# A fused attention and windowed-attention block: both value products behind all four query and key products, and new orders on four engines

## The chip, the cores and the metric

The kernel runs on the 8 cores of one Trainium2 chip. Each core works on 2 of the 16 sequences alone and nothing is exchanged. The metric is the device time of the slowest core in microseconds.

## What is computed

Every sequence has 256 tokens of 128 numbers, all float32. A modulation of a condition vector scales and shifts two layernorms and gates two results. The first part is causal attention of 16 heads; the second is two layers of attention in a window of 64 tokens with 8 heads, followed by a gated feed-forward. The part that the change touches is the start of a layer:

```
mod = (_silu(L0_c) @ L0_wmod).reshape(...)          # sa, ca, ga, sb, cb, gb
x = x + ga * causal_attention(layernorm(x) * (1 + ca) + sa)
h = layernorm(x) * (1 + cb) + sb
for l in range(2):
    qkv = shift_token(h) @ wqkv[l]                  # q, k, v: 8 heads of 64
    q, k = l2norm(q) * qs, l2norm(k) * ks           # over each head
    q, k = rotary_xpos(q, k)
    h = h + local_attention(q, k, v) @ wo[l]
    t = layernorm(shift_token(h)) @ w1[l] + b1[l]   # two halves: a, g
    h = h + (a * gelu(g)) @ w2[l] + b2[l]
x = x + gb * h
```

## The kernel before, in words

Everything stays in SBUF; weights come in once at the start. Two sequences, s = 0 ("a" in the order strings) and s = 1 ("b"), run as two interleaved chains, so that one fills the waits of the other. Each engine's program is made of generators: `scores`, `turns` (transposes of the probabilities, L465), `contexts` (L485 and L505), `exps`, `maxima`, `keeps` (copies of transposed probabilities), and one `sequence` per s, which walks through start, values, enter and, for each layer l, `qkv` and `mlp`. The table `ORDER` holds one string per engine; each letter advances one generator by one step. So the order of instructions on an engine is written out by hand, letter by letter, and an engine runs it strictly in that order: an instruction whose semaphore is not there holds all that stand behind it.

At the start of a layer, `qkv(s, l)` on TensorE (PE) makes six products of 128x512 (L601): query and key halves n = 0 to 3 (`qk`) and values of token tiles t = 0, 1 (`v`). They alternate between two PSUM banks for each s, D0 and D1, chosen by `QB` for `qk` and `VB` for `v`. ScalarE (ACT) squares each query or key product (L754) and copies it to `raw` (L755), which releases the bank (semaphore `l_raw`), and copies each value product to `vl` (L759, semaphore `l_v_sb`). VectorE (DVE) sums the squares by head (L959, `sum`), bounds them (L965, `bound`, semaphore `l_max`); ACT takes logarithm and exponential (L766, L768, `norm`), DVE refines (L972 to L977, `refine`) and multiplies by the rotary tables (L990 and L273); GpSimd (POOL) scales the keys (L391). PE then transposes and adds the two halves back into D0 and D1 (L627, L628, `rot`); the first two of these must wait until the last products have left the banks. ACT copies to `qkT` (L776), the scores follow (L449), DVE masks them and takes maxima (L863), ACT exponentiates (L687). `warm` (L410) puts extra bf16 matmuls in PE's stream at fixed places; 12 stand ahead of the first transposition of s = 1 in layer 1.

In `mlp`, the projection (L584) is followed by a residual add and a shift on DVE (L1001, L922, L923), the layernorm (PE L514, ACT L712, PE L522, ACT L716 and L718, DVE L908 and L916), six w1 products (L646), gelu on ACT (L787, with a table load ahead), products with the other half on DVE (L1020), w2 (L652), and the reload of the exp table (L789).

Of the kernel before, what the change touches and what calls it, by code (L numbers as in the profile page):

```python
# [30 lines left out]
NT = T // P  # L31
# [14 lines left out]
NU = 2 * NT  # L46
# [34 lines left out]
def evac_by_vector(i):  # L81
# [3 lines left out]

ORDER = {
    "pe": (
        "aaaasaasatatastbtbtvtbbtstbtbtstvtbtbtstvtaaatvtstaaataatatasvtaataatatvtabtavtbabtsbbtbatavstbbbtbv"
        "tbbatbvbaaabaabbbaasababaastatatvatavbbbbababaabbsbaabbbsbbtbbbbbbtsvbtbtstvtaaaavtabatbvaabbabbaabb"
        "bbabb"),  # L90
    "act": (
        "aaaaaaeeeaeekeaeebebkeebbbcbekbeeeeekcbeeecekeeeceeekaaecaaaakeaeaaceeaackaeaaecebbebbbbbbaabbbbaaeb"
        "beeaeaaaaababaaabbeaaebbbbbbbebbbeebebeeaaaabbbb"),
    "dve": (
        "aaammmmarmmarmmkarmkmrkmbmkrbkmkmrmmkbmrkmkrmmkmkrbmrkmmrkmkmrmkamrkarmmkaxakaxxaxkmamrkkaxaxxraxkmk"
        "mkrrmkbmrkbrckbykbbycbbayybbyayybymaaamramrkmrakxrkacaxkxacbxxaaaxbxxambmbbrbrmbybybyybbmbkbyyybyrkm"
        "rmrckkrmkcmrkarckkaacbaababbbbab"),
    "pool": (
        "nnnnnlnnnllnnnlnnnaaaannaaaannnnbbbbbbbbnnnnaaaaaaaannbbbbbbbnbnnnnn"),
}  # L100


# [51 lines left out]
def build(nc, xT_in, wmod_in, qk_in, wv_in, wo_a_in, wqkv_in, qks_in, wo_l_in, w1_in, w2_in, cols_in,  # L154
          masks_in, lnmats_in, tables_in, out):
    with ExitStack() as ctx:
# [243 lines left out]
        def _(pe):  # L400
            mm = nc.tensor.matmul

            def need(name, s, k):
                pe.wait_ge(S[name][s], k)

            def warm(n, dst=ps_v[:, 0:T]):


                for _ in range(n):
                    mm(dst, ones[:, 0:P], ones[:], start=True, stop=True)  # L410
# [185 lines left out]
            def qkv(s, l):  # L596
                need("sh", s, 2 + 4 * l)
                pe.wait_ge(L["w_qkv"], 16)

                def product(t, c, bank):  # L600
                    return mm(bank[s], hs[s][:, t * P:(t + 1) * P], w_qkv[:, l, c * UW:(c + 1) * UW], start=True, stop=True)  # L601

                def qk(n):
                    if n >= 2:
                        need("l_raw", s, l * NU + (1, 3)[n - 2])
                    product(n % NT, n // NT, DB[QB[n]]).then_inc(S["l_qk"][s], 1)

                def v(t):
                    need("l_raw", s, l * NU + 2)
                    if t:  # L610
                        need("l_v_sb", s, l * NT + t)
                    product(t, 2, DB[VB[t]]).then_inc(S["l_v"][s], 1)

                for step, n in ((qk, 0), (qk, 1), (qk, 2), (v, 0), (qk, 3), (v, 1)):
                    step(n)
                    yield
                for n in range(NU):
                    k = l * NU + n
                    if n < 2:
                        need(*(("l_v_sb", s, (l + 1) * NT) if n else ("l_raw", s, (l + 1) * NU)))  # L620
                    else:
                        need("l_qkT", s, k - 1)
                    warm(WARM_ROTARY.get((s, l, n), 0), DB[n % 2][s][:, 0:T])
                    need("l_rawk", s, 2 * k + 2)
                    for j in range(HL // 2):
                        cols = slice(j * P, (j + 1) * P)
                        mm(DB[n % 2][s][:, cols], rot1[s][:, n, cols], ident, start=j == 0, stop=False, is_transpose=True)  # L627
                        last = mm(DB[n % 2][s][:, cols], rot2[s][:, n, cols], ident, start=False, stop=j == HL // 2 - 1,  # L628
                                  is_transpose=True)
                    last.then_inc(S["l_qkT_ps"][s], 1)  # L630
                    yield

            def mlp(s, l):
# [16 lines left out]
                for c in range(NHC):  # L650
# [5 lines left out]

            follow("pe", s=scores(), t=turns(), v=contexts(),
                   a=sequence(0, start, values, enter, qkv, mlp), b=sequence(1, start, values, enter, qkv, mlp))

        @block.scalar  # L660
        def _(act):
# [8 lines left out]
            def need(name, s, k):  # L670
                act.wait_ge(S[name][s], k)
# [75 lines left out]
            def qkv(s, l):  # L747
                def qk(n):

                    k = l * NU + n  # L750
                    need("l_qk", s, k + 1)
                    if n >= 2:
                        need("l_ss", s, k - 1)
                    A(squares[s][:, n % 2, :], DB[QB[n]][s], ACT.Square).then_inc(S["l_sq"][s], 1)  # L754
                    A(raw[s][:, n, :], DB[QB[n]][s], ACT.Copy).then_inc(S["l_raw"][s], 1)  # L755

                def v(t):
                    need("l_v", s, l * NT + t + 1)
                    A(vl[s][:, t, :], DB[VB[t]][s], ACT.Copy).then_inc(S["l_v_sb"][s], 1)  # L759

                def norm(g):

                    n = 2 * l + g
                    of = slice(g * NT, (g + 1) * NT)
                    need("l_max", s, n + 1)
                    A(rn[s][:, of, :], ss[s][:, of, :], ACT.Ln, scale=LN_SCALE).then_inc(S["l_rn"][s], 1)  # L766
                    need("l_rn", s, 2 * n + 1)
                    A(rn[s][:, of, :], rn[s][:, of, :], ACT.Exp, scale=-0.5, bias=bias[:, 1:2]).then_inc(S["l_rn"][s], 1)  # L768

                for step, n in ((qk, 0), (qk, 1), (qk, 2), (norm, 0), (v, 0), (qk, 3), (v, 1), (norm, 1)):  # L770
                    step(n)
                    yield
                for n in range(NU):
                    need("l_qkT_ps", s, l * NU + n + 1)
                    g, t = n // NT, n % NT
                    A(qkT[s][:, :, 2 * g:2 * g + 2, t * P:(t + 1) * P],  # L776
                      DB[n % 2][s].rearrange("p (a h t) -> p a h t", a=2, t=P), ACT.Copy).then_inc(S["l_qkT"][s], 1)
                    yield

            def mlp(s, l):  # L780
# [3 lines left out]
                for c in range(NHC):  # L784
# [309 lines left out]
```

## Time and profile before

| | us |
|---|---|
| median of 3 runs | 174.34 (174.22 to 174.53) |
| the profiled execution's own time | 174.26 |
| its span, slowest core (core 7) | 172.5 |
| spans of all cores | 171.6 to 172.5 |
| PE busy in the span | 159.6 |
| DVE busy | 130.4 |
| ACT busy | 126.3 |
| POOL busy | 67.2 |

The span runs from the first to the last instruction of the core. Busy time is that in which an engine executes; a wait on a semaphore is idle. The times below are of core 7, in microseconds from the start of its span. A matmul's busy time is modelled to the end of its pipeline, so consecutive matmuls overlap; what a group costs PE is the distance between starts.

### The profile page before, as it was taken

To read this page: it belongs to the slowest core of one execution; us is meant where nothing else is said; L and a number is where in the kernel's file an instruction comes from. 1 tells how busy PE (TensorE), PEld (TensorE's weight loads), DVE (VectorE), ACT (ScalarE), POOL (GpSimd) and SP (SyncE) were. 2 spreads that over 40 slices of the span, in tenths; PEclk is the share of its full clock that TensorE was granted. 3 is DMA by queue.
4 is the path that set the end of the run, shared out by engine and by line. 5 is a ranking of instruction groups with operands and counts; after the bars stand their busy time and mean duration, and the time that the engine had idled before them with its cause. 6 is when DMAs were issued, how large, how long until landed. Compare 5 with 4: busy or idle time off the path is not lost.

```text
span 172.5 us, 4025 instructions; the slowest of 8 cores (171.6 to 172.5 us)
## 1 busy us (share of the span) xinstructions
PE 159.6 (93%) x1343; PEld 110.7 (64%) x1343; DVE 130.4 (76%) x497; ACT 126.3 (73%) x406; POOL 67.2 (39%) x98
## 2 busy tenths in 40 slices
PE   7998999999999999978989999999999977999893
PEld 5884465657763578855647776657763766777582
DVE  0368888875859989497989778969669996866463
ACT  2469998998967993856748979537989968453853
POOL 0004648497833639233052434151530566240000
PEclk9999999999999999999999999999999999999999
DMA  4899910000000020000002000002000200000001
GB/s 99 248 335 312 296 73 0 0 4 0 6 0 0 4 65 0 4 2 0 0 0 62 2 4 0 0 2 65 2 0 0 61 4 0 4 0 2 4 0 61
DMA packets 3252, 7.41 MB, mean 43 GB/s; under 512 B 544, under 2 KB 1696, under 8 KB 3104
## 3 DMA queue, kind: packets, MB, share of 16 engines
q1 hardware_dynamic: 2800, 6.63, 12.7%
q10 hardware_dynamic: 432, 0.53, 1.3%
q8 instruction: 11, 0.18, 0.4%
q14 instruction: 9, 0.07, 0.1%
HBM read 5.84 MB, written 0.26 MB: 35 GB/s over the span
## 4 chain that ended last, share of the span: by engine, by line
PE 63%; ACT 16%; DVE 15%; issue 2%; POOL 2%; DVEq 0%; ACTq 0%
PE ps_d L601 9%; PE ps_t L465 9%; PE ps_v L485 7%; PE ps_d L584 6%; PE ps_v L410 4%; ACT prob_local L687 4%; PE ps_s L433 3%; PE ps_d L567 3%; PE ps_v L505 3%; PE ps_s L449 3%; PE ps_d L646 3%; PE ps_d L522 2%; DVE probT L883 2%; DVE prob_local L863 2%; ACT L789 2%
## 5 line engine op out<-in xcount | busy, mean ns | idle before, releaser
L374 POOL TENSOR_TENSOR prob_causal<-prob_causal,inv_causal 128x256 f32<-128x256 f32 (+1 forms) x32 | 25.7, 826 | 29.1 <-DVE inv_causal L890 29.0
L391 POOL TENSOR_TENSOR rot<-rot,rn 128x256 f32<-128x256 f32 x32 | 20.7, 674 | 31.0 <-DVE rn L977 27.4
L687 ACT ACTIVATE prob_local<-prob_local,nmx_local 128x128 f32<-128x128 f32 x64 | 24.8, 391 | 8.9 <-DVE nmx_local L863 8.9
L883 DVE COPY probT<-ps_t 128x384 f32<-128x384 f32 (+1 forms) x40 | 24.2, 605 | 7.1 <-PE ps_t L465 6.9
L679 ACT ACTIVATE prob_causal<-prob_causal,nmx_causal 128x128 f32<-128x128 f32 x64 | 28.2, 446 | 0.8 <-DVE nmx_causal L848 0.8
L380 POOL TENSOR_TENSOR prob_local<-prob_local,inv_local 128x512 f32<-128x512 f32 x16 | 16.6, 1039 | 25.9 <-DVE inv_local L894 25.9
L601 PE MATMUL ps_d<-w_qkv,hs 128*128 128x512 f32 x48 | 24.8, 616 | 0.8 <-DVE hs L915 0.6
L863 DVE CUSTOM_DVE_ANT_0 prob_local<-ps_s,masks,rn 128x128 f32<-128x128 f32 x64 | 18.5, 347 | 3.7 <-PE ps_s L449 3.6
L465 PEld LDWEIGHTS ps_t<-tables,prob_causal 128*128 128x128 f32 x96 | 10.5, 140 | 11.7 <-DVE probT L883 5.9
L465 PE MATMUL ps_t<-tables,prob_causal 128*128 128x128 f32 x96 | 16.8, 284 | 1.1 <-DVE probT L883 0.5
L754 ACT ACTIVATE squares<-ps_d 128x512 f32<-128x512 f32 x16 | 9.5, 595 | 10.2 <-PE ps_d L601 10.2
L627 PE MATMUL ps_d<-tables,rot 128*128 128x128 f32 x64 | 14.7, 275 | 0.0
L628 PE MATMUL ps_d<-tables,rot 128*128 128x128 f32 x64 | 14.7, 272 | 0.0
L646 PE MATMUL ps_d<-hT,w 128*128 128x256 f32 x42 | 11.0, 393 | 1.6 <-ACT rot L787 1.3
L679 ACT ACTIVATION_READ_ACCUMULATOR prob_causal<-prob_causal,nmx_causal 128x1 f32 x64 | 12.3, 192 | 0.0
L485 PE MATMUL ps_v<-probT,rot 128*64 128x256 f32 (+1 forms) x128 | 12.2, 332 | 0.0
L687 ACT ACTIVATION_READ_ACCUMULATOR prob_local<-prob_local,nmx_local 128x1 f32 x64 | 12.1, 189 | 0.0
L601 PEld LDWEIGHTS ps_d<-w_qkv,hs 128*128 128x128 f32 x48 | 7.7, 189 | 6.2 <-ACT raw L755 2.4
L848 DVE CUSTOM_DVE_ANT_0 prob_causal<-ps_s,masks 128x128 f32<-128x128 f32 (+1 forms) x32 | 9.8, 352 | 2.4 <-PE ps_d L433 2.2
L959 DVE TENSOR_REDUCE ss<-squares 128x8 f32<-128x512 f32 x16 | 10.8, 680 | 0.3
L273 DVE TENSOR_TENSOR rot<-raw,table 128x512 f32<-128x512 f32 x16 | 10.9, 684 | 0.0
L990 DVE TENSOR_TENSOR rot<-raw,table 128x512 f32<-128x512 f32 x16 | 10.9, 683 | 0.0
(124 smaller groups left out, 349.3 us busy)
## 6 DMA issues: line engine op xcount, KB each, us to landing
w_qkv<-in_wqkv SPq DMA_DIRECT2D x1, 1536.0 KB, 11.9
vl<-vl SPq DMA_DIRECT2D x8, 128.0 KB, 2.4
w<-in_w SPq DMA_DIRECT2D x1, 768.0 KB, 14.3
w_v<-in_wv SPq DMA_DIRECT2D x1, 512.0 KB, 7.5
w_oa<-in_wo_a SPq DMA_DIRECT2D x1, 512.0 KB, 7.4
w_ol<-in_wo_l SPq DMA_DIRECT2D x1, 512.0 KB, 13.2
w<-in_w SPq DMA_DIRECT2D x1, 384.0 KB, 14.8
tables<-in_tables SPq DMA_DIRECT2D x1, 320.0 KB, 8.2
```

Source lines behind the costliest of these rows:

```text
L374: last = nc.gpsimd.tensor_tensor(p, p, inv[0][:, two, t:t + 1].broadcast_to(p.shape), ALU.mult)
L380: nc.gpsimd.tensor_tensor(p, p, inv[1][:, i % NR[1], :].rearrange("p (w b) -> p w b", b=1).broadcast_to(p.shape), ALU.mult).then_inc(norme ...
L391: nc.gpsimd.tensor_tensor(scaled, scaled, rn[s][:, n, HL // 2:].rearrange("p (h b) -> p h b", b=1).broadcast_to(scaled.shape), ALU.mult).t ...
L465: last = nc.tensor.transpose(ps_t[:, b * P:(b + 1) * P], prob[m][:, i % NR[m], b * P:(b + 1) * P], ident)
L485: last = mm(ps_v[j * DV:(j + 1) * DV, cols], V[s][:, t, v:v + DV], probT[0][:, (c * QUAD + h) % NPT[0], of], start=t == 0, stop=t == 1)
L601: return mm(bank[s], hs[s][:, t * P:(t + 1) * P], w_qkv[:, l, c * UW:(c + 1) * UW], start=True, stop=True)
L627: mm(DB[n % 2][s][:, cols], rot1[s][:, n, cols], ident, start=j == 0, stop=False, is_transpose=True)
L646: last = mm(place, w_1[:, l, g, c * P:(c + 1) * P], hT[s][:], start=True, stop=True)
L679: A(p[:, cols], p[:, cols], ACT.Exp, scale=-1.0, bias=nmx[0][:, slot, t:t + 1], accum_out=sums[0][:, slot, t:t + 1]).then_inc(exped, 1)
L687: A(p[:, cols], p[:, cols], ACT.Exp, scale=-1.0, bias=nmx[1][:, slot, b:b + 1], accum_out=sums[1][:, slot, b:b + 1]).then_inc(exped, 1)
L863: last = V_.tensor_tensor_reduce(out=prob[1][:, slot, b * P:(b + 1) * P], in0=ps_s[:, j, p * T + t * P:p * T + (t + 1) * P], in1=mask_loca ...
L883: V_.tensor_copy(probT[m][:, i % NPT[m], :], ps_t[:, 0:n]).then_inc(kept, 1)
```

## The change

In each layer's `qkv` the steps on PE were qk0, qk1, qk2, v0, qk3, v1 and are now qk0, qk1, qk2, qk3, v0, v1, in banks D0, D1, D0, D1, D0, D1. The wait of qk3 is now for the release of qk1's bank, and v0 and v1 wait for the copies of qk2 and qk3. On ACT the steps were qk0, qk1, qk2, norm0, v0, qk3, v1, norm1 and are now qk0, qk1, norm0, qk2, qk3, norm1, v0, v1. The first transposition waits for the copy of v0, the second for that of v1. The four order strings are written anew: the same number of every letter, in other places. Work, sizes and warm matmuls stay as they were.

```diff
-        QB, VB = [0, 1, 0, 0], [1, 1]
+        QB, VB = [0, 1, 0, 1], [0, 1]
...
                 def qk(n):
                     if n >= 2:
-                        need("l_raw", s, l * NU + (1, 3)[n - 2])
+                        need("l_raw", s, l * NU + n - 1)
                     product(n % NT, n // NT, DB[QB[n]]).then_inc(S["l_qk"][s], 1)
 
                 def v(t):
-                    need("l_raw", s, l * NU + 2)
-                    if t:
-                        need("l_v_sb", s, l * NT + t)
+                    need("l_raw", s, l * NU + t + 3)
                     product(t, 2, DB[VB[t]]).then_inc(S["l_v"][s], 1)
 
-                for step, n in ((qk, 0), (qk, 1), (qk, 2), (v, 0), (qk, 3), (v, 1)):
+                for step, n in ((qk, 0), (qk, 1), (qk, 2), (qk, 3), (v, 0), (v, 1)):
...
                     if n < 2:
-                        need(*(("l_v_sb", s, (l + 1) * NT) if n else ("l_raw", s, (l + 1) * NU)))
+                        need("l_v_sb", s, l * NT + n + 1)
...
-                for step, n in ((qk, 0), (qk, 1), (qk, 2), (norm, 0), (v, 0), (qk, 3), (v, 1), (norm, 1)):
+                for step, n in ((qk, 0), (qk, 1), (norm, 0), (qk, 2), (qk, 3), (norm, 1), (v, 0), (v, 1)):
...
     "act": (
...
-        "beeaeaaaaababaaabbeaaebbbbbbbebbbeebebeeaaaabbbb"),
+        "aaeeaeaaaabaabaabbeebbabbabbbbebbeebbeeeaaababbb"),
```

The rows of the order have the line numbers of their own kernel, those of the changed one are 2 lower from L603 on. First, ACT in layer 1 of s = 1, from the third product on; `squares` and `raw` belong to a `qk` step, the two `rn` rows to a `norm` step, `vl` to a `v` step. Before:

```order
L754 ACTIVATE squares<-ps_d 128x512 [waits l_ss1,l_qk1]
L755 ACTIVATE raw<-ps_d 128x512
L766 ACTIVATE rn<-ss 128x16 [waits l_max1]
L768 ACTIVATE rn<-rn,bias 128x16 [waits l_rn1]
L759 ACTIVATE vl<-ps_d 128x512 [waits l_v1]
L754 ACTIVATE squares<-ps_d 128x512 [waits l_ss1,l_qk1]
L755 ACTIVATE raw<-ps_d 128x512
L759 ACTIVATE vl<-ps_d 128x512 [waits l_v1]
```

And now, at the same place:

```order
L774 ACTIVATE qkT<-ps_d 128x2x2x128 [waits l_qkT_ps0]
L764 ACTIVATE rn<-ss 128x16 [waits l_max1]
L766 ACTIVATE rn<-rn,bias 128x16 [waits l_rn1]
L752 ACTIVATE squares<-ps_d 128x512 [waits l_ss1,l_qk1]
L753 ACTIVATE raw<-ps_d 128x512
L774 ACTIVATE qkT<-ps_d 128x2x2x128 [waits l_qkT_ps0]
L752 ACTIVATE squares<-ps_d 128x512 [waits l_ss1,l_qk1]
L753 ACTIVATE raw<-ps_d 128x512
L764 ACTIVATE rn<-ss 128x16 [waits l_max1]
L766 ACTIVATE rn<-rn,bias 128x16 [waits l_rn1]
L757 ACTIVATE vl<-ps_d 128x512 [waits l_v1] x2
```

Both `norm` steps stand ahead of both value copies, the second norm directly ahead of them; the other sequence's `qkT` copies have come between.

Second, ACT after the first gelu (layer 0 of s = 0). Before:

```order
L787 ACT_TABLE_LOAD [waits w1_ps0]
L787 ACTIVATE rot<-ps_d,cols 128x256 [waits w1_ps0] x3
L789 ACT_TABLE_LOAD
L687 ACTIVATE prob_local,sums_local<-prob_local,nmx_local 128x128 [waits maxed]
L687 ACTIVATE prob_local,sums_local<-prob_local,nmx_local 128x128 x3
L776 ACTIVATE qkT<-ps_d 128x2x2x128 [waits l_qkT_ps1] x2
```

And now:

```order
L785 ACT_TABLE_LOAD [waits w1_ps0]
L785 ACTIVATE rot<-ps_d,cols 128x256 [waits w1_ps0] x3
L685 ACT_TABLE_LOAD
L685 ACTIVATE prob_local,sums_local<-prob_local,nmx_local 128x128 [waits maxed]
L685 ACTIVATE prob_local,sums_local<-prob_local,nmx_local 128x128 x3
L774 ACTIVATE qkT<-ps_d 128x2x2x128 [waits l_qkT_ps1] x2
L787 ACT_TABLE_LOAD
```

The exponentials and two `qkT` copies have moved ahead of the reload written in the kernel, and the compiler has put a load of its own ahead of the exponentials: three table loads stand where two stood.

Third, PE near the end, where s = 0 is in its last feed-forward and s = 1 finishes its last attention (L505 are contexts, L584 projections of s = 1, L646 the w1 products of s = 0, L514 the layernorm of s = 1). Before:

```order
L584 MATMUL ps_d<-ctxT,w_ol 128x256
L505 MATMUL ps_v<-probT,vl 64x128 x2
L505 MATMUL ps_v<-probT,vl 64x64 x4
L505 MATMUL ps_v<-probT,vl 64x128 x2
L505 MATMUL ps_v<-probT,vl 64x64 x4
L646 MATMUL ps_d<-hT,w 128x256 x4
L584 MATMUL ps_d<-ctxT,w_ol 128x256 x2
L646 MATMUL ps_d<-hT,w 128x256 x2
L514 MATMUL ps_d<-hs,lnmats 128x256
```

And now:

```order
L584 MATMUL ps_d<-ctxT,w_ol 128x256 x2
L505 MATMUL ps_v<-probT,vl 64x128 x2
L505 MATMUL ps_v<-probT,vl 64x64 x4
L505 MATMUL ps_v<-probT,vl 64x128 x2
L505 MATMUL ps_v<-probT,vl 64x64 x4
L644 MATMUL ps_d<-hT,w 128x256 x2
L584 MATMUL ps_d<-ctxT,w_ol 128x256 x2
L644 MATMUL ps_d<-hT,w 128x256 x2
L514 MATMUL ps_d<-hs,lnmats 128x256
L644 MATMUL ps_d<-hT,w 128x256 x2
```

The last two projections of s = 1 now stand behind one w1 step of s = 0 instead of two, and its layernorm ahead of the last w1 step. On DVE the copy of the last context (L901) now stands ahead of the two rows that prepare the rest of s = 0 (L1010, L1013), which went behind the residual add of s = 1 (L1001); on ACT the last square of s = 1 (L712) now stands ahead of the reload L789.

## Rows read from the trace of the kernel before

**Rows 1.** The page, busy time of each engine

```profile
PE 159.6 (93%) x1343; PEld 110.7 (64%) x1343; DVE 130.4 (76%) x497; ACT 126.3 (73%) x406; POOL 67.2 (39%) x98
```

**Rows 2.** The page, chain that ended last, by engine

```profile
PE 63%; ACT 16%; DVE 15%; issue 2%; POOL 2%; DVEq 0%; ACTq 0%
```

**Rows 3.** Stages: length, busy PE, PEld, DVE, ACT, POOL, clock, DMA

```profile
0.00:45.00 45.00, 42.63 (x338) 28.42 (x339) 30.48 (x155) 35.74 (x132) 21.73 (x40) 1.00 0.43 131
45.00:73.00 28.00, 27.77 (x233) 18.62 (x235) 22.97 (x85) 21.71 (x72) 14.53 (x20) 1.00 0.05 11
...
128.00:149.00 21.00, 18.46 (x193) 12.40 (x190) 18.23 (x72) 15.56 (x56) 10.04 (x13) 1.00 0.06 14
```

**Rows 4.** Who waited for whom: us in total, times, longest

```profile
ACT squares L754 <- PE ps_d L601: 10.2, 10, 3.2
...
PEld ps_d L601 <- ACT raw L755: 2.4, 3, 1.0
```

**Rows 5.** Timeline, end of the causal part: start, us, instruction [idle before]

```profile
73.27 0.58 ACT L705 ACTIVATE ctxT<-ps_v 128x512 f32<-128x512 f32 x1
...
74.11 1.03 PE L584 MATMUL ps_d<-ctxT,w_oa 128*128 128x256 f32 x4
75.97 0.70 PE L514 MATMUL ps_d<-x1T,lnmats 128*128 128x256 f32 x2 [0.84 <-DVE x1T L950]
```

**Rows 6.** Timeline of ACT behind the first gelu

```profile
96.55 1.28 ACT L789 ACT_TABLE_LOAD   x1
97.85 0.40 ACT L687 ACTIVATE prob_local<-prob_local,nmx_local 128x128 f32<-128x128 f32 x1
...
102.90 0.40 ACT L687 ACTIVATE prob_local<-prob_local,nmx_local 128x128 f32<-128x128 f32 x1 [0.90 <-DVE nmx_local L863]
```

**Rows 7.** Timeline of ACT, layer 1 of s = 1

```profile
132.47 0.22 ACT L766 ACTIVATE rn<-ss 128x16 f32<-128x16 f32 x1
...
133.79 0.60 ACT L754 ACTIVATE squares<-ps_d 128x512 f32<-128x512 f32 x1 [0.29 <-PE ps_d L601]
134.29 0.59 ACT L755 ACTIVATE raw<-ps_d 128x512 f32<-128x512 f32 x1
134.78 0.60 ACT L759 ACTIVATE vl<-ps_d 128x512 f32<-128x512 f32 x1
```

**Rows 8.** Timeline of DVE, the same stretch

```profile
128.59 0.35 DVE L863 CUSTOM_DVE_ANT_0 prob_local<-ps_s,masks,rn 128x128 f32<-128x128 f32 x1
...
129.82 0.69 DVE L959 TENSOR_REDUCE ss<-squares 128x8 f32<-128x512 f32 x1
...
140.53 0.34 DVE L863 CUSTOM_DVE_ANT_0 prob_local<-ps_s,masks,rn 128x128 f32<-128x128 f32 x1
```

**Rows 9.** Timeline of PE, the same stretch

```profile
132.63 2.12 PE L601 MATMUL ps_d<-w_qkv,hs 128*128 128x512 f32 x4 [0.20 <-ACT raw L755]
134.93 1.48 PE L410 MATMUL ps_d<-ones 128*128 128x256 bf16 x12 [0.19 <-ACT raw L755]
```

**Rows 10.** Timeline of PE near the end

```profile
156.94 1.99 PE L646 MATMUL ps_d<-hT,w 128*128 128x256 f32 x8
158.76 1.03 PE L584 MATMUL ps_d<-ctxT,w_ol 128*128 128x256 f32 x4
160.33 1.13 PE L646 MATMUL ps_d<-hT,w 128*128 128x256 f32 x4 [0.54 <-ACT rot L787]
161.30 0.59 PE L514 MATMUL ps_d<-hs,lnmats 128*128 128x256 f32 x2
```

**Rows 11.** Timeline of ACT near the end

```profile
159.44 1.21 ACT L787 ACTIVATE rot<-ps_d,cols 128x256 f32<-128x256 f32 x3
160.66 1.28 ACT L789 ACT_TABLE_LOAD   x1
161.96 0.38 ACT L712 ACTIVATE sq<-ps_d 128x256 f32<-128x256 f32 x1
163.13 0.47 ACT L716 ACTIVATE rstd<-ps_d,bias 128x256 f32<-128x256 f32 x1 [0.79 <-PE ps_d L522]
```

**Rows 12.** Timeline of DVE near the end

```profile
157.31 0.68 DVE L901 COPY ctxT<-ps_v 128x512 f32<-128x512 f32 x1
159.83 0.42 DVE L1001 TENSOR_TENSOR y1T<-ps_d,yT 128x256 f32<-128x256 f32 x1 [1.84 <-PE ps_d L584]
```

More of the change, by code:

```diff
@@ L87 @@
     "pe": (
-        "aaaasaasatatastbtbtvtbbtstbtbtstvtbtbtstvtaaatvtstaaataatatasvtaataatatvtabtavtbabtsbbtbatavstbbbtbv"
-        "tbbatbvbaaabaabbbaasababaastatatvatavbbbbababaabbsbaabbbsbbtbbbbbbtsvbtbtstvtaaaavtabatbvaabbabbaabb"
-        "bbabb"),
+        "aaaasaasatatastbtbtstbbtvtbtbtsvtbtbtvtstaaataatvstaaatatatstaatvataatatvtabtbabtsbtvtatavsbbbbtbtbv"
+        "tbbtabvbaaabababbaasababaastatatvatavbbbbababaabbsbbbbabbtabbsbbbbtsvbbtatstvtaaavtaatbbvabbababaabb"
+        "babbb"),
     "act": (
-        "aaaaaaeeeaeekeaeebebkeebbbcbekbeeeeekcbeeecekeeeceeekaaecaaaakeaeaaceeaackaeaaecebbebbbbbbaabbbbaaeb"
-        "beeaeaaaaababaaabbeaaebbbbbbbebbbeebebeeaaaabbbb"),
+        "aaaaaaeeeaeekeeaebebkeebbbbeekcbeeeeckbeeceeekeeceeaakeeaaeacaakeaaaceaeakceaaceebbebbbbbbbababbaebb"
+        "aeeaeaaaaabaabaabbeebbabbabbbbebbeebbeeeaaababbb"),
     "dve": (
-        "aaammmmarmmarmmkarmkmrkmbmkrbkmkmrmmkbmrkmkrmmkmkrbmrkmmrkmkmrmkamrkarmmkaxakaxxaxkmamrkkaxaxxraxkmk"
-        "mkrrmkbmrkbrckbykbbycbbayybbyayybymaaamramrkmrakxrkacaxkxacbxxaaaxbxxambmbbrbrmbybybyybbmbkbyyybyrkm"
-        "rmrckkrmkcmrkarckkaacbaababbbbab"),
+        "aaammmmarmmarmmrkamkmmkmrbkmrmkbkmrmbkrmmkrmkmbkmrkmrkmrmmkrmakrmkmamkrmakaaxxaxkmaaxarkmkxaxkrxxkmk"
+        "kmrmrbkmrkbrkcbykbbycbbbabyyyaybyymaaamramkrmrakxrkacakxacaabaxxbxxxxambbbmbrrbbybyybybbbmmyyybkykrm"
+        "crmrkkrmkcmrkarkckacbaaaabbbbbab"),
     "pool": (
-        "nnnnnlnnnllnnnlnnnaaaannaaaannnnbbbbbbbbnnnnaaaaaaaannbbbbbbbnbnnnnn"),
+        "nnnllnnnnlnnnnlnnnaaaananaaannnnbbbbbbbbnnnnaaaaaaaannbbbbbbbbnnnnnn"),
 }
```

## The prediction

> **What bounds the kernel now.** I read the page's busy times first, then the chain that ended last, then the stages, and last the timeline of each engine at the places where the new orders differ. PE is busy 159.6 of the 172.5 us of the span [rows 1] and holds 63% of the chain, ACT 16% and DVE 15% [rows 2]. The change removes no work from PE, so all that it can give back are PE's waits, about 13 us, and it gives back only those that lie on the chain. The stages show where these are. From 45 to 73 us PE is busy 27.77 of 28.00 [rows 3]: it sets the pace, and no order of it can win there more than 0.23 us, while a bad one can lose. From 128 to 149 us PE is busy 18.46 and DVE 18.23 of 21.00 [rows 3]: here the two sequences are in layer 1, both chains are short of filling work, and DVE goes without a pause from its first sum of squares at 129.82 to the maxima at 140.53 [rows 8]. The clock is granted in full in each of these stages (1.00, [rows 3]), that is the 2.4 GHz level.
>
> **What the reordering of the products is worth by itself.** ACT waits 10.2 us in all for the products of L601, ten times [rows 4]. It is the largest wait that the diff touches, but an engine that isn't the bound loses nothing by it. PE in turn waits for the copies of L755 only 2.4 us, three times [rows 4], and part of that is after the products in question. In layer 1 of s = 1 the fourth query-key product stands at 132.63 in a group with v1 and waited 0.20 us for its bank [rows 9]. So the direct gain of the new bank order is some tenths per layer at most. What matters is where the chain goes next, and I follow that at five places.
>
> **Place 1, to 45 us.** PE is busy 42.63 of 45.00 [rows 3], much of the rest is the start, which the change does not touch. The order of contexts and scores differs. I cost it at nothing; the cover is PE's own work, since at 38 us both orders have issued the same set of steps. Bounds: 0.5 us either way.
>
> **Place 2, 45 to 81 us.** In the new order the copy of the last causal context stands ahead of the exponentials on ACT instead of at 73.27 behind them, and PE does all four remaining projections together behind it, with a transposition of probabilities as filler ahead of the layernorm. Before, the last projections start at 74.11, and the layernorm waits 0.84 us for the residual at 75.97 [rows 5]. That wait could be filled: -0.8 us. Against this stands a new wait a little earlier: v0 and v1 of s = 0 now need the copies of qk2 and qk3, and ACT reaches them only behind exponentials (28), norm0 and a context copy. One qk step costs ACT 0.99 us from start to start (133.79 to 134.78, [rows 7]). If ACT has one such step left when PE comes to v0, PE stands for 0.4 to 0.7 us in a stretch where it has no slack. Net I take -0.2; bounds -0.8 and +0.7.
>
> **Place 3, behind the first gelu.** A third table load stands there. One load costs ACT 1.30 us from start to start (96.55 to 97.85, [rows 6]). The scores' input is copied ahead of it, so that PE isn't held. The exponentials behind it come 1.3 us later, but before the change the next group of them waited 0.90 us for its maxima at 102.90 [rows 6]: 0.4 us late is what is left, and PE has warm matmuls there in front of the transpositions that need it. I take 0, bounds 0 and +1.3.
>
> The Trainium skill (ScalarE: Activation LUTs, section What ACT_TABLE_LOAD costs) puts a switch at about 1.28 us of load and 1.38 us of drain, 2.66 us together. The trace agrees with the load alone, since the exponential starts 1.30 us after the load does [rows 6]; with the page's sum the exponentials would be 2.66 - 0.90 = 1.8 us late instead of 0.4, an estimate by that page.
>
> **Place 4, layer 1 of s = 1.** The new order gives DVE the feed-forward products of s = 1 ahead of the second maxima; a set of maxima is four passes of 0.35 [rows 8], some 1.1 us. So the input of the next products is ready about 1.1 us sooner. But these maxima and the next two sets have to be done all the same, and DVE is full up to 140.53. Before, one set filled the wait for the first squares, from 128.59 to 129.82 [rows 8]; now DVE waits there. 1.1 us sooner and 1.1 us more to do: zero. Then the side effect: norm1 stands directly ahead of both value copies on ACT, and needs the bound of the sums of qk3, which DVE gives after eleven other steps. Before, the warm matmuls ahead of the first transposition start at 134.93 as soon as the copy of qk3 is there [rows 9], and v1's copy starts at 134.78 [rows 7]. Adding up DVE's steps at 0.60 us from start to start for a sum or a rotary product, the bound comes at 134.9, norm1 takes until 135.5, and v0's copy ends at 136.1: the transpositions come 1.2 to 1.5 us later. DVE is the bound at that time, and gets to the maxima of the new scores at about 141 to 141.5 instead of 140.53; further on, the old order waits for an exponential and a copy ahead of the last scores, and the new one has that copy in front. I take 0 at 149 us, bounds -0.5 and +1.5.
>
> **Place 5, the end.** Here the sum has its firmest term. Eight matmuls of w1 take PE from 156.94 to 158.76, so one step 0.91 us [rows 10]. With one step less in front, and the context copy (157.31, [rows 12]) moved ahead of 0.8 us of other work, the last projections start 0.9 us sooner; the residual add follows at 158.9 instead of 159.83 [rows 12]. The layernorm's first product no longer stands behind w1 (161.30 behind 160.33, [rows 10]) and runs at 160.0. ACT: gelu starts 0.2 us later than 159.44, since its second w1 step is later, and ends at 160.9; the square, at 161.96 before, now comes at 160.9, ahead of the reload. But the reload of 1.28 us [rows 11] then lies between the square and the logarithm, which before started at 163.13 [rows 11]: 160.9 + 0.4 + 1.3 = 162.6. From there to the end nothing is changed that waits. Gain 0.5 us; bounds 0 and 0.9.
>
> **The sum.** 0 - 0.2 + 0 + 0 - 0.5 = -0.7 us. Made against the profiled execution's own 174.26 us (span 172.5 and 1.8 around it) that is 173.56; the median of the runs is 0.08 higher, so I predict 173.6.
>
> **Rivals.**
> (a) *Nothing arrives.* PE's work is the same, and at 149 us all meets in the same exponentials. The gain at the end is lost if a wait that I don't see takes its place, such as the square behind a late gelu. Then 174.3. For it: PE's 93% [rows 1]. Against it: the end is a chain without filler, where 0.5 us is hard to lose.
> (b) *Slower: the value copies behind norm1.* The transpositions of a layer wait for the value copies and these for the bound of DVE. If the 1.5 us of place 4 isn't taken up, the time is 174.3 + 1.5 - 0.5 = 175.3. It decides when the DVE steps ahead of the bound take longer than ACT needs for the exponentials that now stand behind the copies, and it would hit all four starts of a layer, so that 0.5 to 0.7 us at place 2 may come on top (176.0). For it: DVE is full there [rows 8], and a wait in front of the queue holds everything. Against it: v is not needed early itself.
> (c) *Slower: the third table load on the path.* 173.6 + 1.3 = 174.9. For it: three loads where two stood, a thing that the order strings don't name. Against it: the 0.90 us of wait [rows 6]. The drain that the page of the Trainium skill adds would speak for this rival.
> (d) *All of it arrives.* Place 2 gives 0.8, place 5 0.9, and half of the 1.1 us of place 4 comes through: 174.3 - 2.2 = 172.1. For it: both earlier products and fewer copies on the chain. Against: DVE's full stretch.
>
> **How the numbers follow.** My forecast 0.40, (a) 0.20, (b) 0.18, (c) 0.10, (d) 0.12. What can be told from no change is about 0.2%, or 0.35 us. The forecast's own range is 173.2 to 174.1, nine tenths of it faster; (d) is faster, so 0.36 + 0.12 = 0.48. Same: 0.04 of the forecast and 0.18 of (a), 0.22. Slower: (b), (c) and the rest of (a), 0.30. The range leaves out the outer half of (d) and what (b) has above 175.5: 172.3 to 175.5. Cases of both signs hold much of the chance, which is why the forecast's own range stands beside it.
>
> **What the profile after would show.** Place 1: PE's stage to 45 us has the same busy time and work done. Place 2: the layernorm product behind the last causal projections with less than 0.3 us of idle time, and a wait of L601 for raw before v0 in layer 0 of s = 0. Place 3: ten table loads, each 1.28 us, the one of L787 not ahead of an instruction that PE waits for; if the wait for maxima behind it is gone and PE idles, (c) is right. Place 4: an idle time of DVE ahead of the first sum of squares, ACT's norm1 waiting for DVE, and the warm matmuls later against the products than before; the maxima of the last scores near 147 us as before. Place 5: the square of s = 1 ahead of the reload, the logarithm directly behind it without the 0.79 us of wait. The forecast is wrong if PE's idle time at 128 to 149 us grows by more than 0.5 us, or if the end from the last context on is not shorter by 0.3 us or more.

## The result, and the profile after

The changed kernel takes 174.66 us (median of 20 runs) and the kernel before 174.41 (20 runs, taken with them). The ratio is 1.0019, with an interval of 1.0010 to 1.0028: 0.3 us slower, at the edge of what can be told from no change. Forecast were 0.7 us less. A few runs of the kernel before and of e10 took 187 to 196 us, with a lower granted clock on the four cores of one die, and the ratios leave them out. Below, the same views of the changed kernel; its slowest core is core 3, and its line numbers are 2 lower from L603 on. First the page: span and busy times, and the chain that ended last.

```profile
span 172.9 us, 4022 instructions; the slowest of 8 cores (172.1 to 172.9 us)
PE 159.4 (92%) x1343; PEld 111.1 (64%) x1343; DVE 130.9 (76%) x497; ACT 127.8 (74%) x407; POOL 69.0 (40%) x98
PE 63%; DVE 21%; ACT 10%; issue 3%; POOL 1%; DVEq 0%; ACTq 0%
```

PE's busy time and its 63% of the chain have not moved [rows 1, 2]. ACT has one instruction more, the third table load, and 1.5 us more busy time. What has moved is the chain: DVE holds 21% of it instead of 15%, ACT 10% instead of 16%. The waits in total (engine and line waiting <- for whom: us, times, longest) show the same shift:

```profile
ACT rn L764 <- DVE ss L963: 8.8, 7, 3.2
...
ACT squares L752 <- PE ps_d L601: 2.0, 3, 1.0
```

ACT's 10.2 us of waiting for the products [rows 4] has shrunk to 2.0, and none of that shows in the time. In its place ACT waits 8.8 us for the bound of DVE, where it waited 0.2 before. The largest wait that the diff touches was one of an engine that had time.

The stages, on core 7 in both kernels ([rows 3] are of core 7). Columns as there: length; busy PE, PEld, DVE, ACT, POOL; clock; DMA. After:

```profile
45.00:73.00 28.00, 27.15 (x245) 18.38 (x243) 22.96 (x86) 21.39 (x68) 14.87 (x19) 1.00 0.05 12
73.00:82.00 9.00, 8.19 (x65) 5.35 (x55) 7.36 (x29) 6.71 (x29) 3.12 (x3) 1.00 0.00 1
...
128.00:149.00 21.00, 18.58 (x228) 13.79 (x226) 18.43 (x70) 15.58 (x53) 10.39 (x13) 1.00 0.06 14
```

And the kernel before in the second of these, which was not shown:

```profile
73.00:82.00 9.00, 7.47 (x76) 4.87 (x66) 7.12 (x28) 5.94 (x24) 3.12 (x3) 1.00 0.00 1
```

PE is 0.62 us less busy from 45 to 73 us (27.77 to 27.15) and 0.72 more from 73 to 82. The clock is granted in full in both.

**45 to 81 us.** PE's timeline of the changed kernel (start, us, instruction [idle before <- who ended it]):

```profile
46.68 0.70 PE L514 MATMUL ps_d<-x1T,lnmats 128*128 128x256 f32 x2 [0.25 <-DVE x1T L948]
...
50.92 1.98 PE L601 MATMUL ps_d<-w_qkv,hs 128*128 128x512 f32 x4 [0.42 <-DVE hs L913]
...
75.54 0.60 PE L465 MATMUL ps_t<-tables,prob_local 128*128 128x128 f32 x4
76.28 0.70 PE L514 MATMUL ps_d<-x1T,lnmats 128*128 128x256 f32 x2
```

At 75.54 a transposition stands where PE waited 0.84 us before [rows 5], and the layernorm of s = 1 has no wait: the filler works. But at the layernorm of s = 0 PE now waits 0.25 us and again 0.42 ahead of its first products. In the kernel before that place reads so, with 16 context matmuls as cover and no wait:

```profile
49.84 1.52 PE L485 MATMUL ps_v<-probT,rot 128*64 128x256 f32 x16
...
51.67 0.59 PE L601 MATMUL ps_d<-w_qkv,hs 128*128 128x512 f32 x1
```

**Behind the first gelu**, ACT of the changed kernel:

```profile
96.87 1.28 ACT L685 ACT_TABLE_LOAD   x1
98.17 0.40 ACT L685 ACTIVATE prob_local<-prob_local,nmx_local 128x128 f32<-128x128 f32 x1
...
100.79 1.28 ACT L787 ACT_TABLE_LOAD   x1
102.09 0.40 ACT L685 ACTIVATE prob_local<-prob_local,nmx_local 128x128 f32<-128x128 f32 x1
```

The third load sits in front of exponentials that waited 0.90 us before [rows 6].

**Layer 1 of s = 1**, DVE, then PE, then ACT of the changed kernel:

```profile
122.58 0.35 DVE L861 CUSTOM_DVE_ANT_0 prob_local<-ps_s,masks,rn 128x128 f32<-128x128 f32 x1 [0.24 <-PE ps_s L449]
...
127.73 0.18 DVE L892 RECIPROCAL inv_local<-sums_local 128x4 f32<-128x4 f32 x1 [0.47 <-ACT prob_local L685]
128.90 0.69 DVE L957 TENSOR_REDUCE ss<-squares 128x8 f32<-128x512 f32 x1 [0.99 <-ACT squares L752]
129.88 0.69 DVE L957 TENSOR_REDUCE ss<-squares 128x8 f32<-128x512 f32 x1 [0.29 <-ACT squares L752]
...
134.77 0.42 DVE L963 TENSOR_SCALAR ss<-ss 128x16 f32<-128x16 f32 x1
...
142.09 0.35 DVE L861 CUSTOM_DVE_ANT_0 prob_local<-ps_s,masks,rn 128x128 f32<-128x128 f32 x1 [0.22 <-PE ps_s L449]
```

```profile
127.11 1.98 PE L601 MATMUL ps_d<-w_qkv,hs 128*128 128x512 f32 x4 [0.41 <-DVE hs L921]
...
133.35 1.10 PE L449 MATMUL ps_s<-qkT 64*64 64x128 f32 x32 [1.23 <-ACT qkT L774]
...
136.32 1.49 PE L410 MATMUL ps_d<-ones 128*128 128x256 bf16 x12
...
140.33 0.66 PE L465 MATMUL ps_t<-tables,prob_local 128*128 128x128 f32 x4 [0.78 <-DVE probT L881]
```

```profile
135.23 0.22 ACT L764 ACTIVATE rn<-ss 128x16 f32<-128x16 f32 x1 [0.96 <-DVE ss L963]
...
135.69 1.31 ACT L757 ACTIVATE vl<-ps_d 128x512 f32<-128x512 f32 x2
```

Where DVE filled its wait for the first squares with a set of maxima [rows 8], it now stands 0.99 + 0.29 us. The bound is given at 134.77, norm1 waits for it, the value copies come behind, and the warm matmuls start at 136.32 instead of 134.93 [rows 9], though the products began earlier. The maxima of 140.53 [rows 8] come at 142.09.

From the maxima at 122.58 to those at 142.09 DVE runs the same instructions as the kernel before from 122.33 to 140.53, in another order, and takes 19.51 us instead of 18.20. The rows of the kernel before with its start and its waits there:

```profile
122.33 0.35 DVE L863 CUSTOM_DVE_ANT_0 prob_local<-ps_s,masks,rn 128x128 f32<-128x128 f32 x1 [1.44 <-PE ps_s L449]
...
125.94 0.18 DVE L894 RECIPROCAL inv_local<-sums_local 128x4 f32<-128x4 f32 x1 [0.17 <-ACT prob_local L687]
126.85 0.48 DVE L1030 SCALAR_TENSOR_TENSOR yT<-ps_d,cols,y1T 128x256 f32<-128x256 f32 x1 [0.73 <-PE ps_d L652]
...
128.44 0.18 DVE L894 RECIPROCAL inv_local<-sums_local 128x4 f32<-128x4 f32 x1 [0.47 <-ACT prob_local L687]
```

Between those two points it waited 0.17 + 0.73 + 0.47 = 1.37 us; now it waits 0.47 + 0.99 + 0.29 + 0.22 = 1.97 us. That is 0.60 of the 1.31 us. The rest is small delays for which the trace names no releaser, the largest 0.26 us at the bound of 134.77 (0.34 us to the next start, 0.08 before) and 0.30 us at a rotary product (140.19 to 141.09, the others 0.60). The late transpositions of s = 1 are not what holds the new scores: PE itself waits 0.78 us for a copy of DVE directly ahead of them (140.33).

**The end**, PE, ACT and DVE of the changed kernel:

```profile
157.85 1.13 PE L644 MATMUL ps_d<-hT,w 128*128 128x256 f32 x4
158.81 1.03 PE L584 MATMUL ps_d<-ctxT,w_ol 128*128 128x256 f32 x4
...
161.00 0.70 PE L514 MATMUL ps_d<-hs,lnmats 128*128 128x256 f32 x2 [0.30 <-DVE hs L921]
```

```profile
161.83 0.39 ACT L710 ACTIVATE sq<-ps_d 128x256 f32<-128x256 f32 x1
162.24 1.28 ACT L787 ACT_TABLE_LOAD   x1
163.56 0.47 ACT L714 ACTIVATE rstd<-ps_d,bias 128x256 f32<-128x256 f32 x1
```

```profile
157.97 0.69 DVE L899 COPY ctxT<-ps_v 128x512 f32<-128x512 f32 x1 [0.45 <-PE ps_v L505]
159.88 0.42 DVE L999 TENSOR_TENSOR y1T<-ps_d,yT 128x256 f32<-128x256 f32 x1 [1.22 <-PE ps_d L584]
```

From the copy of the last context to the residual add it takes 1.91 us instead of 2.52 [rows 12]. One w1 step stands ahead of the projections, the square ahead of the reload, and the logarithm directly behind it, without its 0.79 us of wait [rows 11].

**Where the time is.** In every profile the cores come out of the start with a scatter of up to 1.2 us. Counted from the first maxima of the causal part (DVE, at about 11 us), the eight cores of one kernel agree within 0.1 us; in e2, e3 and e8 some of them fall behind. The table gives the starts of the same steps, and the end of the last instruction, counted so: the median of the eight cores, less that of the kernel before, in us. The fourth column is the difference of the two before it. The experiments are told below; e2 and e3 are left to their place. The last column agrees with the measured times within 0.1 us.

| kernel | input of layernorm, s = 1 (76 us) | first transposition of layer 1, s = 0 (117 us) | last context (156 us) | made between the two | end |
|---|---|---|---|---|---|
| changed | +0.13 | +0.15 | +0.76 | +0.60 | +0.28 |
| e4, value copies ahead of norm1 | +0.13 | +1.13 | +2.18 | +1.05 | +1.71 |
| e5, old layer 1 of s = 1 | +0.12 | +0.16 | +0.36 | +0.20 | -0.11 |
| e6, v0 moved up | +0.12 | +0.16 | +0.76 | +0.60 | +0.29 |
| e7, nine table loads | +0.12 | +0.17 | +0.78 | +0.61 | +0.30 |
| e10, 0.4 us less on DVE | +0.12 | +0.16 | +0.37 | +0.20 | -0.11 |
| e1, before with new end | 0.00 | 0.00 | 0.00 | 0.00 | -0.47 |
| e11, before, 0.4 us less on DVE | 0.00 | 0.00 | -0.39 | -0.40 | -0.39 |
| e8, before, end and filler | +0.63 | +1.01, four cores +1.56 | +1.02, four cores +1.56 | 0.00 | +0.53, four cores +1.08 |
| e9, before, end and mended filler | -0.48 | -0.20 | -0.21 | 0.00 | -0.68 |

Counted from the first transposition of layer 1 of s = 0, in the changed kernel the first product of layer 1 of s = 1 starts 1.22 us sooner, its first transposition 1.08 later, the maxima of 140.5 us 1.24 later and the last context 0.60 later; the end gives back 0.48.

### The profile page after: what moved, and what is told of

The parts are those of the page before. It is cut to its first block, busy times and chain, and to the rows that moved or that the text cites. A ratio compares the mean times of both kernels' runs of the same rounds, so it can differ in the third digit from the quotient of the medians.

```text
span 172.9 us, 4022 instructions; the slowest of 8 cores (172.1 to 172.9 us)
## 1 busy us (share of the span) xinstructions
PE 159.4 (92%) x1343; PEld 111.1 (64%) x1343; DVE 130.9 (76%) x497; ACT 127.8 (74%) x407; POOL 69.0 (40%) x98
## 4 chain that ended last, share of the span: by engine, by line
PE 63%; DVE 21%; ACT 10%; issue 3%; POOL 1%; DVEq 0%; ACTq 0%
PE ps_t L465 9%; PE ps_d L601 7%; PE ps_v L485 7%; PE ps_d L584 6%; PE ps_v L410 4%; PE ps_d L644 4%; PE ps_s L449 4%; DVE prob_local L861 3%; PE ps_v L505 3%; PE ps_s L433 3%; PE ps_d L567 3%; DVE ss L957 2%; PE ps_d L514 2%; PE ps_d L522 2%; DVE probT L881 2%
## 5 line engine op out<-in xcount | busy, mean ns | idle before, releaser
L374 POOL TENSOR_TENSOR prob_causal<-prob_causal,inv_causal 128x256 f32<-128x256 f32 (+1 forms) x32 | 26.6, 853 | 27.1 <-DVE inv_causal L888 26.8
L391 POOL TENSOR_TENSOR rot<-rot,rn 128x256 f32<-128x256 f32 x32 | 21.8, 706 | 32.9 <-DVE rn L975 27.2
L273 DVE TENSOR_TENSOR rot<-raw,table 128x512 f32<-128x512 f32 x16 | 11.9, 742 | 0.0
L465 PE MATMUL ps_t<-tables,prob_local 128*128 128x128 f32 x64 | 10.1, 280 | 1.5 <-DVE probT L881 1.5
L988 DVE TENSOR_TENSOR rot<-raw,table 128x512 f32<-128x512 f32 x16 | 11.3, 707 | 0.0
```

The costliest lines, as they stand in the source:

```text
L374: last = nc.gpsimd.tensor_tensor(p, p, inv[0][:, two, t:t + 1].broadcast_to(p.shape), ALU.mult)
L391: nc.gpsimd.tensor_tensor(scaled, scaled, rn[s][:, n, HL // 2:].rearrange("p (h b) -> p h b", b=1).broadcast_to(scaled.shape), ALU.mult).t ...
L465: last = nc.tensor.transpose(ps_t[:, b * P:(b + 1) * P], prob[m][:, i % NR[m], b * P:(b + 1) * P], ident)
```

## The experiments

A letter of an order string is one step: on PE `t` is a transposition of probabilities, `s` scores, `v` contexts, on ACT `e` exponentials and `c` a context copy, on DVE `m` maxima, `k` a copy of transposed probabilities, `r` a reciprocal of sums, `c` a context copy, `x` a rotary step; `a` and `b` are steps of the two sequences.

### e1: the kernel before, with the end of the new orders only

```
- PE  ...aaaavtabatbvaabbabbaabb bbabb    + PE  ...aaaavtaatbbvabbababaabb babbb
- ACT ...bebeeaaaabbbb                    + ACT ...bebeeaaababbb
- DVE ...karckkaacbaababbbbab             + DVE ...karkckacbaaaabbbbbab
```

> The kernel before, with the changed kernel's order from the last projections on (PE from the last layernorm product of s = 0, ACT from the last gelu, DVE from the last residual add of s = 0); products in the old order. My theory: the end is worth its 0.5 us wherever it stands, so 173.9 us against 174.4 (ratio 0.997), the span from the last context (L505) on shorter by 0.4 to 0.6 us. Rival: the end only takes up what the middle lost (it begins 0.7 us later in the changed kernel, and a late start may hide waits), so no gain, 174.4 (ratio 1.000).

Measured: 0.9976 (0.9966 to 0.9985), 174.01 us, -0.4. The projections follow the last contexts at the distance of the changed kernel (158.04 behind 156.02, there 158.81 behind 156.80). The end is worth 0.4 to 0.5 us wherever it stands.

### e2 and e3: the new product order with old orders around it

e2 is the changed kernel with the old letters in layer 1 of s = 1 (PE, ACT and DVE). e3 has all four old strings and only the new order of products, norms and value copies.

> The changed kernel, with the old letters in layer 1 of s = 1 (about 121 to 149 us) on PE, ACT and DVE, the last exponential of that stretch put behind both value copies; products in the new order, end as changed. My theory: the loss of the changed kernel is made in this stretch, by moving scores and maxima of s = 0 behind the products of s = 1, so it goes: 174.0 us (ratio to before 0.997 to 0.999). Rival: the loss comes from the products themselves, value copies behind the second norm; then it stays at 174.7 or above (1.002).

> The new order of products and banks alone, with the four old order strings letter for letter. The old strings put exponentials between the steps that are now the value copies, so the first transpositions wait for them. My theory: the new product order is worth nothing by itself and needs new strings: slower than before by 1 to 3 us (175.4 to 177.4). Rival: the product order is what gains and the strings only cost: at or below 174.3.

Measured: e2 1.0233 (1.0219 to 1.0247), 178.49 us; e3 1.1033 (1.0992 to 1.1074), 193.21 us. In e2 my theory (174.0) is refuted and the rival's side (174.7 or above) came, 3.8 us above its bound; e3 is 15.8 us above the range of my theory. ACT, then PE of e2:

```profile
137.08 0.22 ACT L764 ACTIVATE rn<-ss 128x16 f32<-128x16 f32 x1 [2.15 <-DVE ss L963]
```

```profile
134.01 2.10 PE L601 MATMUL ps_d<-w_qkv,hs 128*128 128x512 f32 x4 [1.57 <-ACT raw L753]
138.18 2.12 PE L410 MATMUL ps_d<-ones 128*128 128x256 bf16 x12 [2.07 <-ACT vl L757]
```

This is the chain of rival (b): value copies behind norm1, norm1 behind a bound that DVE gives only after a set of maxima. Not all of the 4.0 us is this wait: three cores keep a clock of 1.00 and are 2.9 us behind the kernel before between 117 and 156 us; the other five are 4.6 us behind, and have a lower clock after it (see the last section). The changed kernel's string puts the bound (134.77) ahead of the maxima and so escapes with 0.96 us. In e3 the same happens in every layer: from 45 to 73 us PE is busy 23.61 us, the clock in that stage is 0.88, and ACT waits 20.6 us in all for the bound (both on core 1, the slowest).

So the reordered products alone are no gain that the strings merely trim; they need the new strings to be no loss.

### e4: value copies ahead of norm1

```
- (norm, 0), (qk, 2), (qk, 3), (norm, 1), (v, 0), (v, 1)
+ (norm, 0), (qk, 2), (qk, 3), (v, 0), (v, 1), (norm, 1)
```

> The changed kernel with one edit: on ACT both value copies ahead of the second norm. Rival (b) of the prediction, value copies held by the norm, which waits for DVE's bound: the transpositions of layer 1 of s = 1 start 0.5 us earlier or more, 174.2 or less. My theory: what holds them is PE's own order there (the scores of s = 0 wait for a copy, and both value products are behind them), so nothing changes: 174.6 to 174.8 (ratio to before 1.001 to 1.003).

Measured: 1.0096 (1.0082 to 1.011), 176.14 us. Both expectations missed. ACT of e4:

```profile
137.02 0.60 ACT L757 ACTIVATE vl<-ps_d 128x512 f32<-128x512 f32 x1 [1.28 <-PE ps_d L601]
```

The copies are no longer held by DVE, but by PE's value products, and all ACT steps behind them with them. As the edit acts in all four places at once, it doesn't price the wait of norm1 alone; that is left open. By the table it costs 0.98 us between 76 and 117 us and 0.45 us between 117 and 156 us against the changed kernel, so nowhere does it give anything back.

### e5: the changed kernel, with the old layer 1 of s = 1

Old products, banks, norms and letters there alone; everything else, the new end too, as changed.

```
+ old = lambda s, l: (s, l) == (NS - 1, DEPTH - 1)
+ banks_of = lambda s, l: ([0, 1, 0, 0], [1, 1]) if old(s, l) else ([0, 1, 0, 1], [0, 1])
```

> The changed kernel, but layer 1 of s = 1 alone has the old order of products, banks and norms and the old letters from 121 to 149 us (POOL's too); the end as changed. My theory: the changed kernel's 0.7 us of loss at the last scores is made in this stretch. The stretch then starts 0.1 us late, its fourth transposition waits 0.25 us for keys (their refinement is later in the changed kernel), so 174.45 + 0.3 - 0.45 = 174.2 to 174.3 us, 0.4 under the changed kernel. Rival: the loss is carried in from before 121 us: then 174.6 or more.

Measured: 0.9994 (0.9984 to 1.0003), 174.33 us, beside the same runs of the kernel before as e6 and e7, which stand at 1.0016 and 1.0017. Undoing that one stretch gives 0.4 us, by the table 0.60 - 0.20. DVE of e5 has its filler back (the line numbers are those of e5's own kernel):

```profile
129.50 0.35 DVE L871 CUSTOM_DVE_ANT_0 prob_local<-ps_s,masks,rn 128x128 f32<-128x128 f32 x1
...
130.18 0.69 DVE L967 TENSOR_REDUCE ss<-squares 128x8 f32<-128x512 f32 x1 [0.32 <-ACT squares L761]
```

The 0.20 us that is left arises at the last of these rows: from this set of maxima to the next DVE takes 6.27 us instead of 6.00, with 0.32 us of waiting for the squares where the kernel before has none.

### e6: v0 ahead of the scores of s = 0

```
- PE ...bsbbbbabbtabbsbbbb...
+ PE ...bsbbbbabbtabbbsbbb...
```

> The changed kernel with one step moved on PE: the product v0 of layer 1, s = 1 ahead of the scores of s = 0 that wait 1.23 us for a copy. Theory A, PE's place of these scores holds the transpositions: the warm matmuls start 0.5 us earlier (135.5 instead of 136.0, then v0's copy behind the second norm holds them), and the time falls by 0.2 to 0.5 us against the changed kernel, to 174.2 to 174.5. Theory B, DVE is full and sets the end of the stretch: transpositions 0.5 us earlier, but the last scores within 0.1 us of the changed kernel's, so 174.6 to 174.7.

Measured: 1.0016 (1.0007 to 1.0025), 174.78 us. The value product fills the wait of 1.23 us, but the transpositions come no sooner (1.08 us behind the kernel before, as in the changed one), and the stretch costs +0.60 as before. PE's wait there is not what sets the time.

### e7: the reload directly behind the first gelu, nine table loads

```
- ACT ...bbbbbbbababbaebb aeeaea...
+ ACT ...bbbbbbbababbaaeb beeaea...
```

> The changed kernel with the reload of the exp table directly behind the first gelu, so that nine table loads stand instead of ten. My theory: the tenth costs nothing, as a wait of ACT and warm matmuls of PE take it up; 174.6 to 174.75 as the changed kernel. Rival (c): it costs its 1.3 us or a part, then 174.3 or less. The page's drain of 1.4 us on top would make it 172 to 173.

Measured: 1.0017 (1.0007 to 1.0026), 174.72 us: the tenth load costs nothing. ACT of e7:

```profile
96.76 1.28 ACT L787 ACT_TABLE_LOAD   x1
98.05 0.40 ACT L685 ACTIVATE prob_local<-prob_local,nmx_local 128x128 f32<-128x128 f32 x1
```

A function of the new table starts 1.29 us after the load does, in the changed kernel 1.30 us. The Trainium skill (ScalarE: Activation LUTs, section What ACT_TABLE_LOAD costs) adds 1.38 us of drain to each switch; by that, an estimate, the exponentials of e7 would begin near 99.4. The rows show 98.05, and the measurement decides.

### e8 and e9: the kernel before, with the new end and three swaps at 72 to 76 us

e8: PE's context projection filler `stbbbtbv` to `sbbtbtbv`, ACT's last causal context copy `ecebb` to `ceebb`, DVE `kb` to `bk`. In e9 DVE also does the maxima before the reciprocal that stood ahead of them.

```
                 before             e8                e9
DVE   mkrrmkbmrkbr...    mkrrmbkmrkbr...    mkrmrbkmrkbr...
```

> The kernel before with its products, the changed kernel's end, and three swaps at 72 to 76 us: the copy of the last causal context ahead of the exponentials on ACT, the last two projections of s = 1 ahead of the transposition on PE, the residual add ahead of the copy of probabilities on DVE. My theory: the layernorm of s = 1 starts 0.3 to 0.6 us earlier and that reaches the end, 173.4 to 173.7 us (ratio 0.994 to 0.996). Rival: the exponential that now comes 0.6 us later, or PE's full stretch behind it, takes it back, 174.0 as with the end alone (0.9976).

> As the run with the end and the fill, but with the maxima of s = 0 ahead of the reciprocal that waits for the late exponential on DVE, as the changed kernel has it. My theory: the fill failed by that one place in DVE's queue (the residual add came 0.64 us late, and the clock of several cores fell behind the 1.4 us of PE's wait); mended, the layernorm of s = 1 is 0.3 to 0.6 us earlier than before, 173.4 to 173.8 us (ratio 0.994 to 0.996). Rival: the late exponential holds something else, the layernorm's square on ACT, so nothing or a loss: 174.0 or more.

Measured: e8 1.0062 (1.0049 to 1.0075), 175.54 us, against its expectation; e9 0.9958 (0.9946 to 0.9970), 173.68 us (173.56 to 173.84), faster than both kernels. DVE and PE of e8, core 5:

```profile
75.01 0.18 DVE L894 RECIPROCAL inv_local<-sums_local 128x4 f32<-128x4 f32 x1 [3.78 <-ACT prob_local L687]
...
76.22 0.48 DVE L950 SCALAR_TENSOR_TENSOR x1T<-ps_d,mods,xT 128x256 f32<-128x256 f32 x1
```

```profile
76.75 0.70 PE L514 MATMUL ps_d<-x1T,lnmats 128*128 128x256 f32 x2 [1.42 <-DVE x1T L950]
...
79.16 1.98 PE L505 MATMUL ps_v<-probT,vl 128*64 128x128 f32 x24
```

And DVE, then PE of e9:

```profile
75.03 0.45 DVE L950 SCALAR_TENSOR_TENSOR x1T<-ps_d,mods,xT 128x256 f32<-128x256 f32 x1
```

```profile
75.53 0.70 PE L514 MATMUL ps_d<-x1T,lnmats 128*128 128x256 f32 x2 [0.29 <-DVE x1T L950]
```

The context copy moved ahead of the exponentials makes these later, and in e8 a reciprocal of 0.18 us that waits for them holds four maxima and the layernorm's input: 3.78 us of idle DVE, where the kernel before has 2.33 ahead of the same reciprocal. One letter further on (e9) the maxima and the input go first. The input then comes 0.48 us sooner, of which 0.28 us is lost again by 117 us; the 0.20 left and the 0.48 of the end are the 0.7 us measured.

### e10 and e11: 0.4 us less for DVE in layer 1 of s = 1

In both, one rotary product of 128x512 becomes one of 128x128; the other three quarters of its heads are left out, so the output is no longer that of the block.

```
+ h = slice(0, 1) if (s, l, n) == (1, 1, 1) else slice(0, HL // 2)
```

> The changed kernel, leaving out three quarters of the heads of one cosine product of DVE in layer 1 of s = 1 (128 of 512 columns are computed): 0.4 us less work of DVE at about 131 us. If DVE's full stretch sets the time there, the last scores and the end come 0.3 to 0.4 us earlier: 174.25 to 174.4 us (ratio to before 0.999 to 1.000). If PE's or ACT's order sets it: 174.6 to 174.75.

> The kernel before with the same part left out, 0.4 us less work of DVE at about 132.5 us. If DVE is the bound of this stretch in the kernel before too: 174.0 to 174.1 us (ratio 0.998). If the stretch ends in waits of another engine there: 174.3 to 174.5.

Measured: e10 0.9991 (0.9982 to 1.0000), e11 0.9976 (0.9968 to 0.9985). Taken against the kernel that each is a copy of, that is -0.5 and -0.4 us, by the table -0.40 in both, for a cut whose row shrinks from 0.69 to 0.28 us (here in e10):

```profile
131.65 0.28 DVE L989 TENSOR_TENSOR rot<-raw,table 128x128 f32<-128x128 f32 x1
```

What DVE loses of its work there, the program loses of its time, in the kernel before too. DVE is the bound of this stretch, which PE's 18.46 against DVE's 18.23 of 21.00 us [rows 3] doesn't tell; the waits in the timeline do.

## Why the prediction was right or wrong

The sum was 0 - 0.2 + 0 + 0 - 0.5. By the starts it measured +0.13 to 39 us, 0 from there to 76 us, +0.02 from there over the table load to 117 us, +0.60 in layer 1 of s = 1, and -0.48 at the end: +0.3, as the runs have it.

**Place 1**, zero: +0.13, inside the bounds. PE comes to the same set of steps at 38.66 in the kernel before and at 38.42 in the changed one (core 7), that is 27.58 and 27.71 us behind the first maxima. One wait of PE for `probT` at 22.5 us grew from 0.22 to 0.59 us.

**Place 2**, -0.2, measured 0. The gain came as described: no wait at the layernorm of s = 1. The cost was looked for in the wrong place. The forecast feared v0's wait for `raw`. It is there, 0.86 us on the weight load at 56.95, but the group of four matmuls takes 2.02 us where such a group takes 1.82 without a wait, and the kernel before has a like one (0.68 us, and 1.93). What came on top was 0.25 + 0.42 us at the layernorm of s = 0, where contexts that had covered it were moved away. Its bound, a stretch with 0.23 us of slack in which a bad order can only lose, was the sentence to hold on to. That these two waits are the cause is read from the trace and not tried by an experiment.

**Place 3**, zero: right, by e7. The wait of 0.90 us took most of the 1.3 up. Rival (c) is refuted, and so is the drain behind it.

**Place 4** is the step that failed. It said "1.1 us sooner and 1.1 us more to do: zero", and for norm1 transpositions 1.2 to 1.5 us later, all of it made good at 149 us. The chain of events was the one forecast: products 1.22 us sooner, an idle DVE ahead of the first sum, the bound forecast for 134.9 and seen at 134.77 to 135.19, transpositions 1.08 us later. The size was off, twice. The maxima of the new scores were to come 0.5 to 1.0 us later and came 1.24 later: the forecast took DVE's idle time for the price of an equal gain, but DVE, which was the bound, got the products sooner only by standing idle, and had the same work behind it. And of the 1.24 only 0.64 was made good: behind these maxima DVE waits 0.35 + 0.82 + 0.22 = 1.39 us in its next three waits, against 0.57 + 0.82 + 0.75 = 2.14 in the kernel before, and 0.60 us stayed. e5 shows that the stretch itself makes 0.40 of the 0.60, and its last rows show 0.32 us of DVE's waiting behind the other 0.20; e6 shows that PE's wait there isn't the cause; e10 and e11 show that 0.4 us of DVE work ahead of the maxima is 0.4 us of time, in the kernel before too. No run undoes DVE's longer waiting alone, so how the 0.60 divides between it (0.60 more) and the small delays of DVE's own rows (0.71) stays open. The forecast's own sign of failure was put on PE's idle time, which did not grow (18.46 busy, then 18.58), and so did not catch it.

**Place 5**, -0.5: right, 0.48 by the starts, in the changed kernel and in e1, by the steps named.

**The rivals.** The time is nearest to (a), but not by its reason: the gain at the end was not lost, it was spent by place 4. (b) is real in the code, as e2 and e3 show, and the new DVE string avoids most of it; whether what is left has a part in the 0.6 no run shows. (d) needed half of 1.1 us to come through a full DVE; nothing did. The measured 174.66 lies in the range, and the sign was missed.

## What to carry to other kernels

Ask of each stretch which engine's work shortens the time when cut, and count the waits of that engine alone: here 10.2 us of ACT's waiting for products went down to 2.0 for nothing, while DVE, which waited 0.6 us longer ahead of the new maxima and ran into small delays besides, cost 0.6. Handing a full engine its input sooner gave nothing here, as the filler that bridged its wait was used up to do so. And when one step is moved up in a queue, follow every engine's queue one place further: a 0.18 us reciprocal left in front (e8) turned a gain of 0.7 us into a loss of 1.1, of which 0.55 us is the clock of the next section.

## What the runs showed of the hardware

In e8 all eight cores have the same wait of 1.42 us on PE ahead of the layernorm, and then part ways: cores 2, 4, 5 and 6 have a mean granted clock of 0.990 and spans of 173.3 to 173.7 us, the others 0.999 to 1.000 and 172.4 to 172.6. Core 5 of e8, single microseconds from 79 on (columns as in the stages):

```profile
79.00:80.00 1.00, 1.00 (x13) 0.84 (x14) 0.04 (x1) 0.70 (x2) 0.58 (x1) 0.50 0.00 0
...
81.00:82.00 1.00, 1.00 (x9) 0.93 (x6) 0.93 (x5) 0.73 (x4) 0.00 (x0) 0.50 0.00 0
```

The clock is at its lower level, 0.50 or 1.2 GHz, in the whole of 79 to 82 us, behind a PE that had waited 1.42 and 0.30 us, and the 24 context matmuls at 79.16 take 1.98 us instead of 1.12. The kernel before has 0.84 us of idle time at the same place and 1.00 in that stage. From the layernorm's input to the first transposition of layer 1 the four cores take 42.4 to 42.5 us and the others 41.9, so the lower clock costs 0.55 us; what the spans differ by beyond that is the scatter of the start. As the time is that of the slowest core, one such core is enough.

In e2 five cores of eight have it too (0.988 to 0.990), behind waits of PE of 1.57 and 2.07 us: they take 43.5 us from the first transposition of layer 1 of s = 0 to the last context, the three others 41.9. In both kernels all eight cores run the same program with the same waits, and differ only in when they come there: in e8 the four that fall start the layernorm of s = 1 at 76.39 to 76.75 us and the others at 75.97 to 76.22; in e2 the five that fall are the earlier ones, 75.53 to 75.76, the others 76.33 to 76.37. So a profile of one core doesn't tell whether such a wait will cost the clock.
